# Turning softmax probabilities by DMA instead of on TensorE, from the ninth woven batch on

**Trace summary.** The page is one execution under the profiler, slowest core; times in us unless marked ns, Lnnn a source line. Parts: engine busy times, 40 slices in busy tenths (PEclk is TensorE's granted clock), DMA queues, the critical chain, the costliest instruction groups (busy, mean ns, idle before and its releaser), DMA issues. The chain is left out here.

```text
span 2748.5 us, 62403 instructions
## 1 busy us (share of the span) xinstructions
PE 2651.5 (96%) x21424; PEld 1794.3 (65%) x21424; DVE 1807.5 (66%) x3629; ACT 1559.5 (57%) x3610; POOL 2035.0 (74%) x1994
## 2 busy tenths in 40 slices
PE   6778999999999999999999999999999999999997
PEld 4665666666666666666666666666666666666664
DVE  5787889866676666766666666766667555544543
ACT  5787676665555565555555555555555544444442
POOL 5776887877777777777777777787777677676666
PEclk9999999999999999999999999999999999999999
DMA  5776897866666766766766766776666565555554
GB/s 134 165 138 154 206 226 201 208 147 140 149 144 132 158 143 125 160 141 129 154 141 128 154 143 133 152 142 136 148 136 140 125 132 132 131 133 125 124 125 89
DMA packets 458679, 400.32 MB, mean 146 GB/s; under 512 B 292480, under 2 KB 401024, under 8 KB 458368
## 3 DMA queue, kind: packets, MB, share of 16 engines
q1 hardware_dynamic: 384640, 329.18, 44.7%
q0 software_dynamic: 73728, 67.14, 21.4%
HBM read 228.43 MB, written 100.66 MB: 120 GB/s over the span
## 5 line engine op out<-in xcount | busy, mean ns | idle before, releaser
L45 PE MATMUL bank<-X,W 128*128 128x512 f16 x6144 | 1456.5, 379 | 3.1 <-DVE sg L1459 1.6
L633 POOL TENSOR_TENSOR U<-sg,U 128x512 f16<-128x512 f32 x512 | 615.1, 1201 | 440.6 <-ACT U L1046 440.0
L45 PEld LDWEIGHTS bank<-X,W 128*128 128x128 f16 x6144 | 582.8, 98 | 546.9 <-DVE sg L1459 4.3
L644 POOL DMA_INDIRECT out_dram<-Y,slot_row x512 | 805.2, 1573 | 170.7 <-issue 84.4
L45 PE MATMUL bank<-W,U 128*128 128x256 f16 x6144 | 754.2, 273 | 2.3 <-DVE Y L1437 1.7
L1452 DVE SCALAR_TENSOR_TENSOR sg<-sg,bank 128x512 f32<-128x512 f32 x512 | 351.4, 686 | 507.4 <-ACT sg L1160 506.9
L45 PEld LDWEIGHTS bank<-W,U 128*128 128x128 f16 x6144 | 594.5, 98 | 109.6 <-DVE Y L1437 2.6
L1046 ACT ACTIVATE U<-sg 128x512 f16<-128x512 f32 x512 | 323.1, 631 | 599.0 <-DVE sg L1459 598.6
L1160 ACT ACTIVATE sg<-bank 128x512 f32<-128x512 f32 x512 | 305.1, 596 | 285.5 <-PE bank L45 282.4
L1046 ACT ACTIVATE X<-bank 128x512 f16<-128x512 f32 (+1 forms) x513 | 301.2, 593 | 220.0 <-PE bank L889 215.7
L1437 DVE TENSOR_SCALAR Y<-bank,slots 128x256 f32<-128x256 f32 x512 | 246.0, 480 | 268.3 <-PE bank L45 267.3
(11 more groups left out here) (123 smaller groups left out, 2653.0 us busy)
## 6 DMA issues: line engine op xcount, KB each, us to landing
W<-w_split SPq DMA_DIRECT2D x336, 512.0 KB, 5.6
w_raw<-in_w_dram SPq DMA_DIRECT2D x48, 512.0 KB, 5.6
w_split<-W SPq DMA_DIRECT2D x48, 512.0 KB, 3.5
x_in<-in_x_dram SPq DMA_DIRECT2D x64, 128.0 KB, 2.3
c_in<-in_ctx_dram SPq DMA_DIRECT2D x64, 128.0 KB
x_res<-in_x_dram SPq DMA_DIRECT2D x64, 128.0 KB
out_dram<-x SPq DMA_DIRECT2D x64, 128.0 KB, 1.9
out_dram<-Y,slot_row POOLq DMA_INDIRECT x512, 3.9
```

The source lines that it names most:

```text
L45: mm = eng.matmul(out, stationary(a, k), moving(b, k), start=(first and n == 0), stop=(last and n == len(todo) - 1), skip_group_check=True)
L633: pool.tensor_tensor(U[:, u % 2, LO, f, :], sg[:, f % 2, :], U[:, u % 2, HI, f, :], ALU.subtract).then_inc(s_u_lo, 1)
L644: pool.indirect_dma_start(out=out_rows, out_offset=bass.IndirectOffsetOnAxis(ap=slot_row[:, u % 2, t:t + 1], axis=0), in_=Y[:, t, :], in_o ...
```

**Timings so far.**

| what | before |
|---|---|
| median of 3 runs | 2747.76 us (2747.74 to 2750.92) |
| the profiled execution's own time | 2750.3 us |
| its span in the profile | 2748.5 us |
| TensorE (PE) busy | 2651.5 us, 96% |
| VectorE (DVE) busy | 1807.5 us, 66% |
| ScalarE (ACT) busy | 1559.5 us, 57% |
| GpSimd (POOL) busy | 2035.0 us, 74% |
| queue q1 (issued by SyncE), share of the 16 DMA engines | 44.7% |
| queue q0 (GpSimd's indirect stores), share of the 16 DMA engines | 21.4% |

**Reference program.**

```python
x = x + tanh(g_xattn[0]) * xattn(layernorm(x), ctx_1024, ctx_1024, Wq, bq, Wk, bk, Wv, bv, Wo, bo)
x = x + tanh(g_ffn[0])   * ffn(layernorm(x), router_w1, router_w2, w1, w2, w3)

# xattn: q, k, v projections, rotary positions on q and k, then
attn   = einsum('bhqd,bhkd->bhqk', q, k) * scale
attn_w = softmax(attn, axis=-1)
out    = einsum('bhqk,bhkd->bhqd', attn_w, v)      # then the output projection

# ffn: 16 experts, each takes its top 64 tokens of 512
probs         = softmax((silu(h @ router_w1) @ router_w2).transpose(0, 2, 1))
weights, idx  = top_k(probs, 64);  weights /= weights.sum(-1) + 1e-9
gate, value   = silu(h[idx] @ w1), h[idx] @ w2
output[idx]  += ((gate * value) @ w3) * weights
```

**Modification.** For batches 24 to 63 the chunks of probabilities are no longer transposed by TensorE. ScalarE writes the high part of `Pr` into a float16 tile `PS` in SBUF (in the space of the raw first expert weight, which is free by then), VectorE writes the low part beside it, and SyncE issues one DMA transpose per chunk, of 128 x 1024 float16, from `PS` into `PT`. The high and low split, the product with V, the division and the attention's own split move to other steps. The picks of units 1 to 3 of each four are made in the third step of the unit before instead of the first step of their own.

```diff
         parts = [W1, W2, W3]
         split = [nc.dram_tensor(f"w{i + 1}_split", [E, P, 2, D * F // P], F16).ap() for i in range(3)]
+        PS = raw[0][:, :, :].rearrange("p k f -> p (k f)").bitcast(F16).rearrange(
+            "p (b a h q) -> p b a h q", b=2, a=2, h=4)
         pick = sb("pick", [P, 2, TILES, QE, 2, TOP], F16)
...
             return banks[1] if n >= START or c % 2 == 0 or (n, c) == (START - 1, 3) else banks[5]
+        DMA_FROM = START + E // 2
+        def by_dma(n):
+            return n >= DMA_FROM
+        def turned(n, c):
+            return 4 * (n - DMA_FROM) + c
...
         s_p_hi = sem("p_hi")
         s_p_lo = sem("p_lo")
+        s_ps_hi = sem("ps_hi")
+        s_ps_lo = sem("ps_lo")
+        s_pT_in = sem("pT_in")
         s_pv = sem("pv")
...
                         sp.dma_start_transpose(KT[:, n % 2, e, :, :], K_wide[:, e, :]).then_inc(s_kT_in[e], 16)
+            def turn_probabilities(n, c):
+                if has(n) and by_dma(n):
+                    sp.wait_ge(s_ps_lo, turned(n, c) + 1)
+                    sp.wait_ge(s_pv, 4 * n + c - 1)
+                    need(sp, s_pT_in, 16 * turned(n, c))
+                    sp.dma_start_transpose(PT[:, c % 2, :, :, :].rearrange("p a h q -> p (a h) q"),
+                                           PS[:, c % 2, :, :, :].rearrange("p a h q -> p (a h q)")
+                                           ).then_inc(s_pT_in, 16)
...
             for u in range(0, UNITS, 2):
                 t = START + u // 2
+                turn_probabilities(t - 1, 3)
                 if u >= E:
...
                     next_weights(0, u + 1)
                     next_weights(1, u + 1)
+                turn_probabilities(t, 0)
                 store(t - 2)
+                turn_probabilities(t, 1)
                 next_weights(2, u + 1)
...
                     next_weights(0, u + 2)
                     next_weights(1, u + 2)
-                turn_att(t - 1)
+                if not by_dma(t - 1):
+                    turn_att(t - 1)
                 if u < E:
...
                 if u < E:
                     next_weights(1, u + 2)
+                turn_probabilities(t, 2)
+                if by_dma(t - 1):
+                    turn_att(t - 1)
                 turn_qk(t + 2)
...
                     if s == 4:
                         rotate_sum(t + 2)
-                    if s == 5:
+                    if s == 5 and not by_dma(t - 1):
                         att_low(t - 1)
                     if s == 6:
                         rstd(t)
+                        if by_dma(t - 1):
+                            att_low(t - 1)
                     if s == 7:
...
             def turn_p(n, c):
-                if not has(n):
+                if not has(n) or by_dma(n):
                     return
...
                     pe.wait_ge(s_v_lo, n + 1)
                     need(pe, s_att_sb, n)
-                pe.wait_ge(s_p_lo, g + 1)
+                if by_dma(n):
+                    pe.wait_ge(s_pT_in, 16 * (turned(n, c) + 1))
+                else:
+                    pe.wait_ge(s_p_lo, g + 1)
                 for hh in range(4):
...
                     if s == 1 and k == 0:
                         turn_logits(g, t)
+                    if s == 1 and by_dma(t - 1):
+                        weigh_v(t - 1, 2)
                     if s == 2:
-                        weigh_v(t - 1, 3)
+                        if not by_dma(t - 1):
+                            weigh_v(t - 1, 3)
                         project_out(t - 2)
                     if s == 3:
+                        if by_dma(t - 1):
+                            weigh_v(t - 1, 3)
                         project_qk(t + 3)
                     if s == 4:
-                        weigh_v(t, 0)
+                        if not by_dma(t):
+                            weigh_v(t, 0)
                         route_2(t - 4)
                     if s == 5:
+                        if by_dma(t):
+                            weigh_v(t, 0)
                         route_1(t - 3)
                     if s == 6:
+                        if not by_dma(t):
+                            weigh_v(t, 1)
+                        project_v(t + 2)
+                    if s == 7 and by_dma(t):
                         weigh_v(t, 1)
-                        project_v(t + 2)
...
                     if u:
                         down(u - 1, f)
-                    if s == 0:
+                    if s == 0 and not by_dma(t - 1):
                         weigh_v(t - 1, 2)
...
                     g = 4 * n + c
                     act.wait_ge(s_min_done, g + 1)
-                    need(act, s_p_T, g - 1)
+                    if by_dma(n) and turned(n, c) > 1:
+                        act.wait_ge(s_ps_lo, turned(n, c) - 1)
+                    else:
+                        need(act, s_p_T, g - 1)
                     for h in range(4):
...
             def p_high(n, c):
-                if has(n):
+                if has(n) and by_dma(n):
+                    if turned(n, c) == 0:
+                        act.wait_ge(w_lo[0], E)
+                    need(act, s_pT_in, 16 * (turned(n, c) - 1))
+                    act.wait_ge(s_exp_done, 4 * n + c + 1)
+                    high(PS[:, c % 2, HI, :, :], Pr[:, c % 2, :, :]).then_inc(s_ps_hi, 1)
+                elif has(n):
                     g = 4 * n + c
...
                         x_high(t + 3)
                     if s == 1:
-                        p_high(t - 1, 3)
+                        if not by_dma(t - 1):
+                            p_high(t - 1, 3)
+                        if by_dma(t):
+                            p_high(t, 0)
                     if s == 2:
...
                         exps(t, 1)
                     if s == 3:
-                        p_high(t, 0)
+                        p_high(t, 1 if by_dma(t) else 0)
                     if s == 4:
                         exps(t, 2)
-                        att_high(t - 1)
+                        if not by_dma(t - 1):
+                            att_high(t - 1)
                     if s == 5:
-                        p_high(t, 1)
+                        p_high(t, 2 if by_dma(t) else 1)
+                        if by_dma(t - 1):
+                            att_high(t - 1)
                         norm_x(t + 4)
...
                         tokens(q + 1, QE * i + f)
                     if s == 7:
-                        p_high(t, 2)
+                        p_high(t, 3 if by_dma(t) else 2)
             u_high(UNITS - 1, FC - 1)
...
             def p_low(n, c):
-                if has(n):
+                if has(n) and by_dma(n):
+                    dve.wait_ge(s_ps_hi, turned(n, c) + 1)
+                    dve.tensor_tensor(PS[:, c % 2, LO, :, :], Pr[:, c % 2, :, :], PS[:, c % 2, HI, :, :],
+                                      ALU.subtract).then_inc(s_ps_lo, 1)
+                elif has(n):
                     g = 4 * n + c
...
                         weighted(previous(u, f)[0] - 1, previous(u, f)[1])
                     if s == 0:
-                        p_low(t - 1, 2)
+                        p_low(t - 1, 3 if by_dma(t - 1) else 2)
                     if s == 4:
-                        p_low(t, 0)
+                        p_low(t, 1 if by_dma(t) else 0)
                     if f == 0 and u:
...
                         x_stats(t + 5)
                     if s == 2:
-                        p_low(t - 1, 3)
+                        if not by_dma(t - 1):
+                            p_low(t - 1, 3)
+                        if by_dma(t):
+                            p_low(t, 0)
                         x_moments(t + 5)
                     if s == 3:
                         add_att(t - 2)
+                    if s == (4 if by_dma(t - 1) else 3):
                         divide(t - 1)
...
                         h_moments(t - 2)
                     if s == 6:
-                        p_low(t, 1)
+                        p_low(t, 2 if by_dma(t) else 1)
                     if s == 2 and g is not None and k == 0:
...
                     gate(u, f)
-                    if f == 0 and q + 1 < NQ:
-                        picks(q + 1, i)
+                    if f == 0 and i == 0 and q + 1 < NQ:
+                        picks(q + 1, 0)
                     if s == 0:
...
                         norm_h(t - 2)
                     gated(u, f)
+                    if f == 2 and i + 1 < QE and q + 1 < NQ:
+                        picks(q + 1, i + 1)
                     if f == 0 and u < E:
                         weights(2, u)
                     if f in (1, 2) and u + 1 < E:
```

**Predicted.** The prediction took TensorE to bound the woven stage: 2747.8 - 69 (transposes) - 2 (earlier picks) + 7 (late weights, late transposes, longer VectorE list) = 2684 us, between 2672 and 2714 us.

**After the run.** Change in run time: -1.7%.

The changed kernel takes 2702.72 us (2701.22 to 2705.82, 4 runs) beside 2747.94 us for the kernel before: a ratio of 0.9834, 95% interval 0.9822 to 0.9847, or 45 us less. That is inside the range forecast, 2672 to 2714 us, and 19 us above the 2684 us expected.

A forecast was written before the change was run, and what follows sets the result against it.

The forecast's parts named there:

- TensorE bounds the woven stage, so what leaves its stream shortens the kernel: Woven stage, batches 24 to 63: TensorE busy 199.56 of 200 us; removing 160 chunks' transposes at 0.43 us saves 69 us.
- The charge of 7 us for late weights, late transposes and a longer VectorE list: Whole changed kernel: 7 us added to the forecast time for late weights, late transposes and VectorE's longer list.
- VectorE's slower split is to blame: Fifth step, from a follow-up's theory B: the SBUF split delays the bias at least 0.4 us per batch; no chance given.
- The earlier picks, put at 2 us: Woven stage: making picks earlier removes occasional TensorE waits, such as one of 1.14 us; 2 us gained over the stage.
- DMA has room: Attention batches: four DMA transposes add 5 to 9 us per batch, a share of 0.84 to 0.94, full but not over.
- The way to a slower kernel that the forecast named: DMA becomes the bound: transposes holding all 16 engines 3.5 us need 41.8 us per batch; kernel near 2790 us; slower, chance 0.11.

**Why the forecast direction and range held, and why the gain was smaller than expected.**

**The main cause.** The change takes about 70 us of transposes out of TensorE's stream and gives about 34 us of that back in one place: in the fifth step of each batch TensorE now waits for VectorE's bias of Q and K, because the division and the output of the attention were moved ahead of that bias and the product with V, which used to cover the time, was moved away. With the bias put back ahead of the division, and nothing else altered, the kernel took 2681.8 us in place of 2702.7, and the wait fell from 21.2 us to 2.6 us between 700 and 2100 us. So 21 us are shown by a run; by the trace of that run some 14 us of the loss are left, and no run took them away.

**TensorE bounds the woven stage, so what leaves its stream shortens the kernel: right.** TensorE was busy 199.6 of 200 us. With four transposes in between, the products before and after them started 1.74 us apart (1419.61 and 1421.35 in the trace before); without, they start 1.30 us apart (1412.72 and 1414.02 after). That is 0.44 us for each of 160 chunks, about 70 us. The kernel with the bias moved back is 67.5 us faster than the one before, 8 us of it from the earlier picks, so some 60 us of these 70 were reached.

**The charge of 7 us for late weights, late transposes and a longer VectorE list: this is the term that failed.** It measured about 34 us, and all that was found of it lies in VectorE's list, in its order and not in its length. The routing product started 1.60 us after the value product before the change, with 0.31 us of other work in between, and 2.04 us after it, with none; in batches without a bias it starts at 1.29 us. The loss of 0.75 us in 36 batches is 27 us. The experts' down product then starts 0.24 us behind the routing product in place of 0.08, another 6 us, and a few batches wait longer: 34 us in all. The forecast had summed what was added to VectorE and compared it with VectorE's free time; it had not followed, step by step, which operation TensorE waits for and what the change puts ahead of it. Busy share could not show this: VectorE was at 74% of the stretch from 1100 to 1300 us, and late all the same.

**That VectorE's slower split is to blame was the rival, and it fell.** The split in SBUF takes 1058 ns on average against 680 ns from PSUM, but with it moved behind the bias the kernel took 2711.6 us, slower, and the wait for the bias was still 20.1 us in 34 batches. Only in five of 36 batches, where the split took over 1.4 us, did it delay the bias, by about 1 us in all. What decides is what stands between the bank's filling and its freeing, not how long the list is.

**The earlier picks, put at 2 us: too low.** The picks alone make the kernel before 8 us faster (2741.0 against 2749.1 us), and taken out of the changed kernel they cost 14.6 us (2717.3 us). Whether they are worth more together with the rest the times alone do not settle, as the intervals of the two differences overlap; but the trace of the changed kernel without them has a reason. Four splits in SBUF took 2.66 to 2.78 us there, each ending 0.55 us after the second of two GpSimd operations, the bias came late behind them, and the routing product started about 1.4 us later in these four batches: some 6 us.

**DMA has room: right, at the low end of 5 to 9 us per batch.** From 690 to 2050 us the DMA share was 0.68 before and 0.83 after. A batch takes 40.8 us before and 39.8 us after (96 gate and value products each, 3198 and 3280 of them in 1360 us), so it uses 0.83 x 39.8 - 0.68 x 40.8 = 5.3 us more of all 16 engines, 1.3 us per transpose. The way to a slower kernel that the forecast named needed 3.5 us (its 41.8 us per batch for that case adds up to 41.7). TensorE's list of waits in this stretch has none on a transpose or a weight, though the weights' median time to landing rose from 5.6 to 6.1 us.

**The sum.** 70 us, plus 8 for the picks, less 34, is 44 us; 45 were measured. The forecast had 69 + 2 - 7 = 64. Its range held because it reached 30 us above the expected time, and because the picks gave 6 us more than forecast: the margin covered a charge that was nearly five times too small, and that part is luck.

**What was tried to get the rest.** Leaving the bias late but putting the product with V back ahead of the routing product fills 8 us of the wait (2695.0 us). Doing both gave 2701.3 us: that product waits for the attention's output, now second in VectorE's list, and starts 0.10 us after it ends. Moving the bias alone is the best of what ran.

**What to carry to other kernels.**

When work leaves the bounding engine, the gain is what the engine's stream loses less the new waits, and those are found by walking the other engines' lists in order: for each operation that the bounding engine waits for, ask what the change puts ahead of it and which covering work it takes away. A helper engine with a quarter of its time free can still be late at one place in every round. When one list has two operations that each free a bank, put first the one whose consumer comes first, and move the other's consumer to a later step.

**What the runs showed of the hardware that was not expected.**

With both inputs in SBUF the same VectorE operation takes very different times, according to what GpSimd does. From the groups by line and form between 1000 and 2000 us, the low split of a chunk, first before (one input in PSUM), then after (both in SBUF), with busy us and mean ns:

```profile
L1276 DVE TENSOR_TENSOR PT<-bank,PT 128x512 f16<-128x512 f32 x98 | 66.7, 680 | 0.0
```

```profile
L1337 DVE TENSOR_TENSOR w_raw<-Pr,w_raw 128x512 f16<-128x512 f32 x100 | 105.8, 1058 | 0.0
```

Over all 160 splits in SBUF the range is 0.67 to 2.13 us; over the 256 of the kernel before it is 0.62 to 0.69 us. Two of the 160 in the timeline of the kernel after, with GpSimd's instructions beside them:

```profile
1414.15 0.43 POOL L622 TENSOR_TENSOR aT<-r_a,aT 128x128 f16<-128x128 f32 x1
...
1414.62 0.68 DVE L1337 TENSOR_TENSOR w_raw<-Pr,w_raw 128x512 f16<-128x512 f32 x1
...
1414.94 1.38 POOL L664 TENSOR_TENSOR U<-sg,U 128x512 f16<-128x512 f32 x1 [0.36 <-ACT U L1093]
...
1424.91 1.42 POOL L664 TENSOR_TENSOR U<-sg,U 128x512 f16<-128x512 f32 x1
...
1425.46 1.42 DVE L1337 TENSOR_TENSOR w_raw<-Pr,w_raw 128x512 f16<-128x512 f32 x1
```

The split that starts while GpSimd is idle takes 0.68 us. The one that starts during GpSimd's operation ends at 1426.88, 0.55 us after that operation ends at 1426.33, as if it had mostly waited for it. All 160 fit this. The 34 that start while GpSimd computes nothing take 0.67 or 0.68 us. Of the 126 that start during a GpSimd operation, 117 end 0.54 to 0.60 us after that operation; the other nine take 0.68 to 0.77 us, and there it is GpSimd's operation that ends later, by 0.56 or 1.0 us.

The Trainium skill, SBUF — State Buffer, section "SBUF: two separate sides", says that VectorE and GpSimd share a port pair which one of them holds for a whole instruction, and that a VectorE operation with two SBUF inputs needs it against a GpSimd operation that reads SBUF. By that rule these times are what one should see, and the trace agrees, also in that the split with one SBUF input never took more than 0.69 us.

On the path to the end this cost little here: about 1 us in the changed kernel, in the five batches where the split took over 1.4 us and delayed the bias, and some 6 us where the picks were put back and four splits took 2.66 to 2.78 us.
